# Attention of a two-layer block: score banks in two alternating pairs, one bank for values, outputs and projection, and a new order of TensorE

**Profile.** The page is one execution under the profiler, slowest core; times in us unless marked ns, Lnnn a source line. Parts: engine busy times, 40 slices in busy tenths (PEclk is TensorE's granted clock), DMA queues, the critical chain, the costliest instruction groups (busy, mean ns, idle before and its releaser), DMA issues. The chain is left out here.

```text
span 2449.7 us, 44257 instructions
## 1 busy us (share of the span) xinstructions
PE 1972.9 (81%) x13907; PEld 1361.8 (56%) x13907; DVE 1724.5 (70%) x3616; ACT 1222.1 (50%) x2352; POOL 660.1 (27%) x524
## 2 busy tenths in 40 slices
PE   4765788878885999999999999899899897466665
PEld 2433455555553766676676676566666665233333
DVE  5664666666664776677677676588888887489887
ACT  2533444444444656556565664455655554344442
POOL 0330000000001444444444445112221211144443
PEclk9998999999997999999999999899999999688887
DMA  5663222222210000000000000000000000011110
GB/s 199 177 182 88 65 61 64 60 60 60 61 51 1 1 1 1 0 0 0 0 0 0 0 0 1 1 0 0 0 0 0 0 0 0 31 39 39 39 39 22
DMA packets 113074, 82.00 MB, mean 33 GB/s; under 512 B 14248, under 2 KB 105632, under 8 KB 112384
## 3 DMA queue, kind: packets, MB, share of 16 engines
q1 hardware_dynamic: 109144, 75.09, 10.4%
q10 hardware_dynamic: 3880, 6.28, 0.8%
HBM read 49.83 MB, written 27.30 MB: 31 GB/s over the span
## 5 line engine op out<-in xcount | busy, mean ns | idle before, releaser
L1136 POOL TENSOR_TENSOR b_hidlow<-b_hid,b_hidhigh 128x512 fp32r<-128x512 f32 x272 | 350.4, 1288 | 402.8 <-ACT b_hidhigh L1174 402.8
L873 ACT ACTIVATE a_prob<-a_t 128x512 f32<-128x512 f32 x384 | 208.4, 595 | 190.5 <-PE a_t L755 190.5
L911 DVE TENSOR_REDUCE a_negmax<-a_s 128x4 f32<-128x1024 f32 (+1 forms) x192 | 234.6, 1222 | 91.0 <-PE a_s L729 91.0
L1305 DVE TENSOR_TENSOR b_gu<-b_act_g,b_u 128x512 f32<-128x512 f32 x256 | 174.3, 681 | 170.8 <-ACT b_act_g L1194 170.7
L1194 ACT ACTIVATE b_act_g<-b_g 128x512 f32<-128x512 f32 x272 | 162.8, 598 | 219.7 <-PE b_c L1092 204.3
L1174 ACT CAST b_hidhigh<-b_hid 128x512 fp32r<-128x512 f32 x272 | 167.6, 616 | 52.2 <-DVE b_hid L1314 52.2
L1103 PE MATMUL b_out<-b_hidhigh,b_wdhigh 128*128 128x512 f32 x272 | 156.0, 573 | 30.0 <-DVE xT L1320 28.6
L1314 DVE TENSOR_TENSOR b_hid<-b_gu,b_c 128x512 f32<-128x512 f32 x256 | 174.2, 681 | 4.2
L687 POOL COPY a_vst<-v 128x256 f32 (+1 forms) x32 | 12.8, 401 | 515.5 <-PE a_oT L780 515.5
L749 PE MATMUL a_t<-a_mT,selm 64*128 64x256 bf16 (+1 forms) x1024 | 99.4, 244 | 44.5 <-ACT a_prob L873 44.5
L1663 POOL TENSOR_TENSOR c_adtu<-upto,c_adt 128x512 f32<-128x512 f32 x64 | 64.7, 1041 | 257.8 <-DVE c_adt L1742 257.8
(11 more groups left out here) (337 smaller groups left out, 4940.9 us busy)
## 6 DMA issues: line engine op xcount, KB each, us to landing
parts_q<-a_partq SPq DMA_DIRECT2D x128, 128.0 KB, 2.3
a_qst<-parts_q SPq DMA_DIRECT2D x128, 128.0 KB
a_kst<-parts_k SPq DMA_DIRECT2D x256, 48.0 KB
parts_k<-a_partk SPq DMA_DIRECT2D x48, 128.0 KB, 2.4
a_kst<-parts_k SPq DMA_DIRECT2D x128, 32.0 KB
d_xg<-xT SPq DMA_DIRECT2D x16, 256.0 KB, 2.3
d_mod<-modrows SPq DMA_DIRECT2D x16, 256.0 KB, 3.1
out<-xT SPq DMA_DIRECT2D x16, 256.0 KB, 2.0
```

The lines of the kernel that those rows point to most:

```text
L873: nc.scalar.activation(out, src, ACT.Exp, scale=float(HD) ** -0.5).then_inc(exp_done, 1)
L911: nc.vector.tensor_reduce(out, src, X, ALU.max, negate=True).then_inc(max_done, 1)
L1136: nc.gpsimd.tensor_tensor(hidp[1][:, slot, :], hid[:, (p + s) % 2, :], hidp[0][:, slot, :].bitcast(F32), ALU.subtract).then_inc(hlow_done, 1)
L1305: nc.vector.tensor_tensor(gu[:, (p + s) % 2, :], act_g[:, (p + s) % 2, :], ps_u[(p + s) % 2][:], ALU.mult).then_inc(gu_done, 1)
```

**Old kernel.**

- median of 3 runs: 2448.6 us (2447.87 to 2451.05)
- the profiled execution: 2451.84 us, with a span of 2449.7 us
- PE busy (matmuls), of the span: 1972.9 us (81%)
- DVE busy, of the span: 1724.5 us (70%)
- ACT busy, of the span: 1222.1 us (50%)
- first and last instruction on the score banks: 196.2 us and 737.6 us
- mean granted TensorE clock, of full speed: 0.941

**Computes.**

```python
q, k, v = (split_heads(q), split_heads(k), split_heads(v))
scores = jnp.einsum('bhqd,bhkd->bhqk', q, k)
causal = jnp.tril(jnp.ones((Tx, Tx), dtype=bool))
scores = jnp.where(causal[None, None], scores, -jnp.inf) / np.sqrt(HEAD_SIZE)
attn = jax.nn.softmax(scores, axis=-1)
out = jnp.einsum('bhqk,bhkd->bhqd', attn, v)
out = out.transpose(0, 2, 1, 3).reshape(Bx, Tx, Ex)
return out @ Wo.T + bo
...
x = x + ga * _L0_attn_ref(h, L0_attn_Wq, L0_attn_Wk, L0_attn_Wv, L0_attn_Wo, L0_attn_bo)
```

**Modification.** There are two pairs of score banks, used in turn by the units (`pair_of`). For that, three banks become one: the values' result, the outputs by query, the turned attention and the projection share `ps_oT`. The turned maxima move into the pair of score banks that their step's third unit used. TensorE has a new order: `by_query` goes behind the first unit of `scores_t`, the turn back or projection behind the second, and `values` behind the third. `attn` has two buffers, ScalarE's copies move accordingly, and VectorE normalises between the first and second maxima. The gated projection and its addition to `xT` are two steps, of which the second goes behind the turned maxima. No arithmetic is added or removed.

```diff
-        attn = sb("attn", [P, 2, P])
+        attn = [sb(f"attn{s}", [P, 2, P]) for s in range(2)]
-        ps_s = pb("s", 2)
+        ps_s = [pb(f"s{j}", 2) for j in range(2)]
         ps_t = [pb(f"t{j}") for j in range(3)]
-        ps_oT, ps_o, ps_x = pb("oT"), pb("o"), pb("x")
-        ps_mT = ps_x[:, 0:T // 2].bitcast(BF16)
-        ps_aT, ps_wo = ps_x[:, 0:T], ps_x[:, T:2 * T]
+        ps_oT = pb("oT")
+        ps_o, ps_aT, ps_wo = ps_oT, ps_oT[:, 0:T], ps_oT[:, T:2 * T]
+        pair_of = lambda f, u: (f + u) % 2
+        ps_mT = [ps_s[pair_of(f, 2)][:, 0:T // 2].bitcast(BF16) for f in range(2)]
...
                 pe.wait_ge(max_done, UNITS * n + u + 1)
                 heads = by_head(f, s)
-                banks = [ps_s[:, 0:512], ps_s[:, 512:1024]]
+                pair = ps_s[pair_of(f, u)]
+                banks = [pair[:, 0:512], pair[:, 512:1024]]
...
-            def turn_max(n):
+            def turn_max(n, f):
...
             def by_query(n, f):
 
                 pe.wait_ge(oT_done, n + 2)
-                pe.wait_ge(attn_ready, n + 1)
...
                         scores(n + 1, nf, nslot, 0)
                     pe.wait_ge(mT_done, n + 1)
                     scores_t(n, f, s, 0)
+                    if not first:
+                        by_query(n - 2, f)
                     if ahead:
                         scores(n + 1, nf, nslot, 1)
+                    scores_t(n, f, s, 1)
+                    if not first:
+                        pe.wait_ge(attn_ready, n)
+                    if old(b):
+                        (turn_back, project)[f](b - 2, s)
+                    if ahead:
+                        scores(n + 1, nf, nslot, 2)
+                    scores_t(n, f, s, 2)
+                    if old(b):
+                        pe.wait_ge((aT_done, wo_done)[f], b - 1)
                     if not (first and f == 0):
                         values(n - 1, 1 - f, b if f else b - 1, s if f else 1 - s)
-                    if not first:
-                        by_query(n - 2, f)
-                    if old(b):
-                        (turn_back, project)[f](b - 2)
                     if ahead:
-                        scores(n + 1, nf, nslot, 2)
-                    scores_t(n, f, s, 1)
-                    scores_t(n, f, s, 2)
-                    if ahead:
-                        if old(b):
-                            pe.wait_ge((aT_done, wo_done)[f], b - 1)
-                        turn_max(n + 1)
+                        turn_max(n + 1, nf)
...
             def epilogue():
+                by_query(2 * NB - 2, 0)
+                pe.wait_ge(attn_ready, 2 * NB)
+                turn_back(NB - 2, 0)
+                project(NB - 2, 0)
+                pe.wait_ge(wo_done, NB - 1)
                 values(2 * NB - 1, 1, NB - 1, 1)
-                by_query(2 * NB - 2, 0)
-                pe.wait_ge(wo_done, NB - 2)
-                turn_back(NB - 2)
                 by_query(2 * NB - 1, 1)
-                project(NB - 2)
-                pe.wait_ge(wo_done, NB - 1)
-                turn_back(NB - 1)
-                project(NB - 1)
+                pe.wait_ge(attn_ready, 2 * NB + 1)
+                turn_back(NB - 1, 1)
+                project(NB - 1, 1)
 
...
                     probabilities(n, f, 0)
+                    probabilities(n, f, 1)
+                    if f == 0 and old(b):
+                        turn_back(b - 2)
+                    probabilities(n, f, 2)
                     if not (first and f == 0):
                         take_o(n - 1, 1 - f)
-                    if f == 0 and old(b):
-                        turn_back(b - 2)
-                    probabilities(n, f, 1)
-                    probabilities(n, f, 2)
...
-            def maxima(n, u):
+            def maxima(n, f, u):
                 dve.wait_ge(s_ready, UNITS * n + u + 1)
+                pair = ps_s[pair_of(f, u)][:]
                 if u == 0:
                     out = negmax[:, 0, :, :].rearrange("p r i -> p (r i)")
-                    src = ps_s[:].rearrange("p (h t) -> p h t", t=P)
...
                 dve.wait_ge(mT_ready, n + 1)
-                nc.vector.tensor_copy(mT[f][:], ps_mT).then_inc(mT_done, 1)
-
-            def normalise(n, f, link):
+                nc.vector.tensor_copy(mT[f][:], ps_mT[f]).then_inc(mT_done, 1)
+
+            def normalise(n, f, s, link):
                 dve.wait_ge(o_ready, n + 1)
                 o = ps_o[:].rearrange("p (j h w) -> p j h w", j=2, w=VW)
                 link(nc.vector.reciprocal(rden[:], o[:, :, :, HD]))
-                dst = attn[:, :, HALF * HD * f:HALF * HD * (f + 1)].rearrange("p j (h d) -> p j h d", d=HD)
+                dst = attn[s][:, :, HALF * HD * f:HALF * HD * (f + 1)].rearrange("p j (h d) -> p j h d", d=HD)
                 nc.vector.tensor_tensor(dst, o[:, :, :, 0:HD], bc(rden[:].unsqueeze(3), [P, 2, HALF, HD]), ALU.mult
                                         ).then_inc(attn_ready, 1)
 
-            def residual(b, link):
+            def gate(b):
                 dve.wait_ge(wo_ready, b + 1)
-                link(nc.vector.tensor_scalar(gated[:], ps_wo, k.bo[:], k.mod[:, 0, 2, ds(b, 1)], ALU.add, ALU.mult))
-                dve.sem_inc(wo_done, 1)
+                nc.vector.tensor_scalar(gated[:], ps_wo, k.bo[:], k.mod[:, 0, 2, ds(b, 1)], ALU.add, ALU.mult
+                                        ).then_inc(wo_done, 1)
+
+            def residual(b):
+                dve.wait_ge(wo_done, b + 1)
                 x = k.xT[:, ds(b * T, T)]
                 nc.vector.tensor_tensor(x, x, gated[:], ALU.add)
...
             def prologue():
-                dve.sem_inc(max_done, 1)
+                dve.sem_inc(max_done, 2)
...
@@ -953,28 +960,31 @@
                 for f in range(2):
                     n = 2 * b + f
                     ahead = not (last and f == 1)
+                    nf = 1 - f
                     if ahead:
-                        maxima(n + 1, 0)
-                        maxima(n + 1, 1)
-                    if f == 0 and old(b):
-                        dve.wait_ge(aT_ready, b - 1)
+                        maxima(n + 1, nf, 0)
                     if not first:
-                        normalise(n - 2, f, ch.link)
+                        normalise(n - 2, f, 1 - s, ch.link)
+                    if ahead:
+                        maxima(n + 1, nf, 1)
                     if f == 1 and old(b):
-                        residual(b - 2, ch.link)
+                        gate(b - 2)
                     if ahead:
-                        maxima(n + 1, 2)
+                        maxima(n + 1, nf, 2)
                         split_max(n + 1, ch.link)
-                        turn_max(n + 1, 1 - f)
+                        turn_max(n + 1, nf)
+                    if f == 1 and old(b):
+                        residual(b - 2)
```

More of the change, by code:

```diff
@@ L759, in scores_t @@
                             last.then_inc(st_ready, 1)
-            def turn_max(n):
+            def turn_max(n, f):
                 pe.wait_ge(mparts_ready, n + 1)
                 for j in range(2):
-                    last = nc.tensor.transpose(ps_mT[:, j * P:(j + 1) * P], mparts[:, j, :], k.identb[:])
+                    last = nc.tensor.transpose(ps_mT[f][:, j * P:(j + 1) * P], mparts[:, j, :], k.identb[:])
                 last.then_inc(mT_ready, 1)
@@ L791, in by_query, with turn_back, project @@
                 last.then_inc(o_ready, 1)
-            def turn_back(b):
-                pe.wait_ge(attn_ready, 2 * b + 3)
+            def turn_back(b, s):
                 for j in range(2):
-                    last = nc.tensor.transpose(ps_aT[:, j * P:(j + 1) * P], attn[:, j, :], k.ident[:])
+                    last = nc.tensor.transpose(ps_aT[:, j * P:(j + 1) * P], attn[s][:, j, :], k.ident[:])
                 last.then_inc(aT_ready, 1)
-            def project(b):
+            def project(b, s):
                 pe.wait_ge(aT_done, b + 1)
@@ L806, in prologue @@
                     scores(0, 0, 0, u)
-                turn_max(0)
+                turn_max(0, 0)
             def body(b, s, first=False, last=False):
@@ L884, in body @@
                     probabilities(n, f, 0)
+                    probabilities(n, f, 1)
+                    if f == 0 and old(b):
+                        turn_back(b - 2)
+                    probabilities(n, f, 2)
                     if not (first and f == 0):
                         take_o(n - 1, 1 - f)
-                    if f == 0 and old(b):
-                        turn_back(b - 2)
-                    probabilities(n, f, 1)
-                    probabilities(n, f, 2)
             def epilogue():
+                turn_back(NB - 2)
                 take_o(2 * NB - 1, 1)
-                turn_back(NB - 2)
                 turn_back(NB - 1)
@@ L901, in _ @@
             ch = Chain(dve, steps, 16)
-            def maxima(n, u):
+            def maxima(n, f, u):
                 dve.wait_ge(s_ready, UNITS * n + u + 1)
```

(15 more changed lines are left out.)

**Outcome.** Faster: a run takes 4.3% less time than it did.

| | before | after |
|---|---|---|
| median | 2449.8 us (2447.9 to 2453.7, 4 runs) | 2344.9 us (2341.2 to 2348.2, 4 runs) |
| ratio to before | | 0.9569 (95% interval 0.955 to 0.9589) |
| span of the profiled execution | 2449.7 us | 2339.0 us |
| maxima, first to last start | 197.5 to 737.6 us | 196.6 to 629.4 us |
| copies of the values' result between 300 and 600 us | 35 | 44 |

The change is faster by 4.3%. Nearly the whole gain is in the attention: the stretch from the first to the last maximum is 540.1 us before and 432.8 us after, 107.3 us less, out of 110.7 us between the two spans. Busy times of the whole program hardly move (PE 1972.9 us before, 1976.2 us after), so no work went away: the idle time in between did.

The account below looks back on a forecast made before the run. The prediction took VectorE's round as the bound: 5.6 + 0.6 + 0.7 = 6.9 us a step against 8.7 before, over 60 steps 108 us less, so about 2341 us, with a range of 2317 to 2378 us.

Parts of the forecast that it names:

- a chain through two engines: Attention step before, 8.7 us: TensorE stops for each maximum, for ACT and for DVE, while no engine is full.
- The three waits: TensorE before: weight loads waiting for maxima, ACT's scores by key and DVE's turned maxima, 2.8 us a step together.
- 5.9 us of TensorE's work: Attention step: what is left of the old step on TensorE without its waits for maxima, ACT and turned maxima.
- VectorE's round: Attention after the change: DVE's work bounds, busy 5.6 us a step, of which three maxima are 3.7 us.
- 0.6 us uncovered: Between the split and the next maximum: the turn on TensorE and first scores stay uncovered, estimated 0.6 us a step.
- 0.7 us of allowance: Attention step after: 0.7 us added for latencies, loops and imperfect meetings.
- (8.7 - 6.9) x 60 = 108 us: Whole attention: old step less new step, over 60 steps, saves 108 us, giving about 2341 us.
- Removing the wait for the maximum: TensorE's scores: it no longer waits for the maximum just begun; that wait was part of 2.8 us a step.
- interleaving the units by key: Scores by key: other TensorE work before each second and third unit, so ACT is done by then; no separate size.
- covering the split by the values: End of a step: TensorE's values run over the third maximum and the split; no separate size.
- The shared bank's waits: Shared bank: added waits, as values wait for the projection's reader, end before TensorE gets there; no size given.
- the strongest way to a slower end: Single shared bank chains values through turn back, every engine waits: 9.0 us a step, 2468 us; slower by over 0.2%: 0.04.

**Why the time came out as predicted, and which steps were wrong.**

The main cause: TensorE stood still for 1.68 us in a step of the attention, of which there are 64, and the change fills these holes, to 0.06 us. It waited for ScalarE's exponentials, for the maximum just begun and for the split of the maxima. A step fell from 8.57 to 6.87 us, and the program from 2449.8 to 2344.9 us.

- **The pace before is a chain through two engines, with no engine full.** Right. Between 300 and 600 us matmuls waited 24.0 us for exponentials, 23.4 us for maxima and 8.5 us for the split, 1.6 us a step, and after the change none of the three is left.
- **The three waits cost 2.8 us a step, so 5.9 us of TensorE's work are left.** Wrong, and this is the step that failed. The 2.8 us were read from the weight loads' waits. A weight load begins to wait while the matmuls ahead of it still run, as one such wait in the kernel before shows:

```profile
404.86 0.10 PEld L749 LDWEIGHTS a_t<-a_mT,selm 64*128 64x128 bf16 x2 [0.96 <-ACT a_prob L873]
404.86 0.23 PE L749 MATMUL a_t<-a_mT,selm 64*128 64x128 bf16 x2 [0.69 <-ACT a_prob L873]
```

  Over 35 steps the wait for the exponentials reads 38.8 us in the weight loads' rows and 24.0 us in the matmuls'. The matmul rows give 1.6 us a step, and 8.57 - 1.6 = 7.0 us of work, near the 6.87 us that a step takes after the change. The Trainium skill, TensorE: Matmul & The Clock Gate, section "Step-by-step: what each phase is for", says that TensorE pulls weight loads ahead of matmuls in flight where the two do not conflict. The trace agrees, by the 0.96 and 0.69 us just shown.
- **VectorE's round then bounds: 5.6 us of work, 0.6 us uncovered, 0.7 us of allowance, 6.9 us a step.** The sum was right, as a step takes 6.87 us, but the bound was not. With each maximum cut in half, 1.6 us less of VectorE a step, the kernel took 2340.4 us, 4.5 us less than the changed kernel. With 0.43 us a step of mask matmuls taken from TensorE it took 2325.8 us, 19.1 us less. TensorE bounds. VectorE is busy 243.43 / 44 = 5.5 us a step after the change, so the 1.3 us added to its work stood for holes in its row that are there because it waits for TensorE. That 5.6 + 1.3 us come out near TensorE's 6.9 us, which had been read as 5.9, is chance. VectorE is close behind all the same: the split ends 0.14 us before the turn of the maxima starts. Of the 27.5 us of work taken from TensorE 19.1 us came off, and 24.7 us with VectorE lightened; this difference alone is within the spread of the runs.
- **(8.7 - 6.9) x 60 = 108 us.** Two small misses cancel. The old step was counted 0.13 us too long (400 us over 46 copies, where the first and last maximum give 8.57 us), and 60 steps were taken where the attention has 64. Measured are 1.70 us over 63 steps, 107 us.
- **Removing the wait for the maximum, interleaving the units by key, and covering the split by the values.** The mechanism was right, and the runs split it. The new order with one single pair of score banks took 2373.9 us against 2451.1 before, so the order carries about 77 us (3.1%) and the second pair the other 1.2%. That kernel still has the shared bank and the two buffers of the attention result; the new order with the three separate banks of before was not run. With only the second unit by key put back behind the third by query, the kernel took 2407.4 us, 62 us more: matmuls again waited 0.7 us a step for the exponentials. The third part, the values over the split, was not run alone; that it matters is argued from the trace, where the split's wait in the matmul rows is 8.5 us before and none after.
- **The shared bank's waits end before TensorE gets there.** Right in this order, as no matmul waits for a reader of that bank. It was the true danger, as the strongest way to a slower end said: with two pairs and the shared bank, but outputs, turn back and values all ahead of the third unit by query as before, the kernel took 2551.6 us, 4.1% more than before, at 10.1 us a step, where the prediction had put this danger at 9.0. The second pair is paid for with two of the three separate banks, and in the order that was run the trade is a loss. That order has the values last of the three, where before they came first; the old sequence on the shared bank was not run.

The 2341 us of the prediction are 4 us from the measured time, and part of that is luck: TensorE's work was read 1.0 us a step too low, and allowances of 1.3 us on VectorE's work made up for it.

The Trainium skill, Perfetto Trace Analysis, section "Identifying the Most-Contended Engine", advises against the matmul busy share as a measure of TensorE's headroom and names the weight loads' busy share among the better ones. Here the weight loads are busy 194.13 / 300 = 65%, the matmuls 99% and VectorE 243.43 / 300 = 81%, in a stretch where taking over a quarter off VectorE's work changed 4.5 us. For the question whether any hole is left to fill, the matmul rows told it. By the weight loads' share VectorE would have been the fuller engine, and the measured times decide against that.

**What to carry to other kernels.**

A wait stands twice in the profile, once before a weight load and once before a matmul, and neither row is its price. Here the weight loads' rows read too much (2.8 us a step where 1.70 came off), and the matmul rows were near when the waits were long (1.6 us). For a short wait the matmul rows read too little: with one pair of score banks they showed 0.15 us a step, and the step was 0.44 us longer. Take TensorE's work as the step less the matmuls' waits, a little less still when many waits are short, and compare it with the other engines before naming the bound. When banks are short, first look for an order in which other work lies between a producer and its consumer: here it gave 77 us with one pair of score banks, and it made the merged bank harmless, while the second pair and the merged bank without that order cost 100 us against the kernel before.

**What the runs showed of the hardware that was not expected.**

- The first weight load of full-height work in float32, behind a block of half-height bf16 matmuls, waited 9.3 / 44 = 0.21 us after mask matmuls of 256 columns and 18.7 / 44 = 0.42 us after ones of 512, in every step, with "issue" named as the cause. With the last two mask matmuls removed the second wait was 14.3 / 45 = 0.32 us. The new order alternates such blocks more often, but no run shows that this holds the step at 6.87 us. Nor is the change of height shown to be the reason: in the kernel before, the outputs' first load waits 6.9 / 35 = 0.20 us behind the values, which are of full height and float32 as well.
- In the kernel with two pairs, the shared bank and the work ahead of the third unit by query, TensorE waited 1.26 us for VectorE, ran 0.70 us of matmuls and waited 1.03 us again. Right behind that the granted clock stood at 0.58 and 0.56 for two windows of 2 us, near the lower of its two levels, and the values took 2.79 us in place of 1.51. Matmuls are busy 218.38 of 300 us there, at a mean clock of 0.95; the clock was 1.00 before (241.23 us busy, waits of up to 0.7 us) and after (297.33 us). Whether the long waits are the reason was not tested by itself.
